# A transformer tower on one core: the order of the prologue's maxima, token values and low parts, and more constant products

## The edit

In the prologue TensorE's first two token-value products (`ev_product` 0 and 1 of the second sequence) move from ahead of the first score to behind scores 0 and 1, the other two and the mixing products move to later scores, and the counts of `keep_busy` between and behind the scores change. VectorE's low parts 2 and 3 of queries and keys move from behind maximum 20 to behind maxima 18 and 19.

```diff
             for n in range(MG, LEAD):
                 max_of(first, n)
-            for n in (2, 3):
-                qk_low(first, n)
+
+                if n >= LEAD - 3 and n < LEAD - 1:
+                    qk_low(first, n - LEAD + 5)
...
             for j in range(ND):
                 tok_queries(second, j)
-            for i in range(ND):
-                ev_product(second, i, EV_FIRST)
             first("v_made", NT)
             first("qk_l", 2)
             for n in range(MG):
                 scores_for_max(0, 0, n, True)
 
-                if n in (2, 4):
-                    second("ev_made", n // 2)
-                    ev_product(second, n // 2 + 1, EV_FIRST)
-                elif n in (7, 8, 10, 11):
-                    j, part = divmod(n - 7, 3)
+                if n in (0, 1, 4, 6):
+                    i = (0, 1, 4, 6).index(n)
+                    if i >= ND:
+                        second("ev_made", i - 1)
+                    ev_product(second, i, EV_FIRST)
+                elif n in (9, 10, 12, 13):
+                    j, part = divmod(n - 9, 3)
                     if not part:
                         second("hot_made", NT)
                         second("ev_made", ND + j + 1)
                     mix_part(second, j, part, MIX_FIRST)
                 else:
                     keep_busy(7, 1)
-            keep_busy(7, 3)
+            keep_busy(7, 5)
             turn_max(first, 0)
             scores_for_max(0, 0, MG)
-            keep_busy(7, 2)
+            keep_busy(7, 3)
             first("max_l", 1)
             for n in range(MG + 1, LEAD):
                 scores_for_max(0, 0, n)
-                keep_busy(7, 1)
+                keep_busy(7, 3 if n + 1 < LEAD else 1)
```

## The computation

```python
def _L0_tok_ref(idx, v, Wk, Wq, Wv):
    e = one_hot(idx, 256)
    K = einsum('ts,bsv->btv', pos_embd, e) @ Wk.T        # pos_embd: Toeplitz, lower triangle
    Q = e @ Wq.T
    attention = where(causal, einsum('btv,bsv->bts', Q, K), 0)
    return einsum('bts,bsv->btv', attention, e @ Wv.T) + 0.001
def _L0_attn_ref(x, qkv_w, qkv_b, out_w, out_b):
    q, k, v = split(x @ qkv_w.T + qkv_b)                 # 16 heads of 16
    attn = softmax(einsum('bnhd,bmhd->bhnm', q, k) / 4)
    return einsum('bhnm,bmhd->bnhd', attn, v) @ out_w.T + out_b
h = _L0_tok_ref(x, ...)
h = h + _L0_attn_ref(layernorm(h), ...)
h = h + _L0_ffn_ref(layernorm(h), ...)                   # gelu(x W1 + ...) W2 + ...
```

## Baseline

| | |
|---|---|
| median of 3 runs | 494.06 us (493.67 to 494.55) |
| the profiled execution | 494.4 us, span in the trace 492.6 us |
| TensorE (PE) busy | 471.5 us, 96% of the span |
| VectorE (DVE) busy | 335.5 us, 68% |
| ScalarE (ACT) busy | 275.5 us, 56% |
| chain that ended last | PE 87%, DVE 7%, ACT 3% |
| mean granted TensorE clock | 0.991 of full |

### Profiler output for the unedited kernel

The page is one execution under the profiler, slowest core; times in us unless marked ns, Lnnn a source line. Parts: engine busy times, 40 slices in busy tenths (PEclk is TensorE's granted clock), DMA queues, the critical chain, the costliest instruction groups (busy, mean ns, idle before and its releaser), DMA issues.

```text
span 492.6 us, 7241 instructions
## 1 busy us (share of the span) xinstructions
PE 471.5 (96%) x2665; PEld 330.3 (67%) x2665; DVE 335.5 (68%) x727; ACT 275.5 (56%) x502; POOL 62.6 (13%) x88
## 2 busy tenths in 40 slices
PE   4989899999999999999999999999999999998995
PEld 3877545575878855576878855566878855535685
DVE  3674977745877887745877887745877987715624
ACT  6566347675354377675353377675353377684441
POOL 3119000000300320001300320001300320001200
PEclk9999979999999999999999999999999999999999
DMA  7509024000450244000350244000350144000001
GB/s 213 204 13 116 24 43 67 1 3 23 72 57 0 38 74 67 1 3 23 69 61 1 36 74 65 3 1 23 68 62 1 33 77 65 3 1 2 0 1 43
DMA packets 14850, 21.32 MB, mean 43 GB/s; under 512 B 3168, under 2 KB 7136, under 8 KB 14816
## 3 DMA queue, kind: packets, MB, share of 16 engines
q1 hardware_dynamic: 14528, 20.61, 23.8%
q10 hardware_dynamic: 288, 0.26, 0.2%
HBM read 5.92 MB, written 2.10 MB: 16 GB/s over the span
## 4 chain that ended last, share of the span: by engine, by line
PE 87%; DVE 7%; ACT 3%; DMA 1%; issue 1%; SPq 0%; DVEq 0%; POOL 0%
PE bank L1155 13%; PE bank L1166 13%; PE bank L1077 11%; PE bank L1350 10%; PE bank L1339 10%; PE bank L953 8%; PE bank L1058 5%; DVE row_max L704 4%; PE bank L977 3%; PE bank L1254 2%; PE bank L971 2%; PE bank L993 2%; PE bank L1182 1%; PE bank L1041 1%; PE bank L1345 1%; PE bank L1321 1%
## 5 line engine op out<-in xcount | busy, mean ns | idle before, releaser
L704 DVE TENSOR_REDUCE row_max<-bank 128x1 f32<-128x512 f32 x256 | 163.3, 684 | 49.1 <-PE bank L1077 47.9
L509 ACT ACTIVATE probs<-bank 128x512 f32<-128x512 f32 x256 | 138.4, 603 | 71.5 <-PE bank L1155 70.9
L1077 PE MATMUL bank<-k_stack,q_stack 80*128 80x512 f32 x256 | 106.1, 421 | 1.9 <-DVE row_max L704 1.0
L1155 PE MATMUL bank<-q_stack,k_stack 98*128 98x512 f32 x256 | 100.7, 432 | 0.5 <-ACT probs L509 0.2
L1155 PEld LDWEIGHTS bank<-q_stack,k_stack 98*128 98x128 f32 x256 | 46.0, 191 | 58.9 <-ACT probs L509 35.4
L1166 PE MATMUL bank<-probs,v_ext 128*32 128x512 f32 x512 | 69.1, 612 | 0.7 <-ACT probs L509 0.7
L1077 PEld LDWEIGHTS bank<-k_stack,q_stack 80*128 80x128 f32 x256 | 48.8, 192 | 23.6 <-DVE row_max L704 15.3
L1350 PE MATMUL bank<-w_h,hot 128*128 128x272 f32 x256 | 57.1, 289 | 0.0
L1350 PEld LDWEIGHTS bank<-w_h,hot 128*128 128x128 f32 x256 | 43.6, 189 | 1.2 <-ACT hot L547 0.9
L365 POOL TENSOR_TENSOR rstd<-var_eps,minus_half 128x2 f32<-128x2 f32 x16 | 11.5, 721 | 252.9 <-DVE var_eps L655 252.9
L1350 PE MATMUL bank<-w_l,hot 128*128 128x272 f32 x128 | 36.9, 288 | 0.0
(11 more groups left out here) (178 smaller groups left out, 767.1 us busy)
## 6 DMA issues: line engine op xcount, KB each, us to landing
k_stack<-qk_h SPq DMA_DIRECT2D x32, 128.0 KB, 3.9
q_stack<-qk_h SPq DMA_DIRECT2D x32, 128.0 KB, 4.9
k_stack<-qk_l SPq DMA_DIRECT2D x16, 128.0 KB, 4.4
q_stack<-qk_l SPq DMA_DIRECT2D x16, 128.0 KB, 5.3
out_dram<-h SPq DMA_DIRECT2D x14, 128.0 KB, 4.0
probs<-in_idx_dram SPq DMA_DIRECT2D x5, 256.0 KB, 3.2
probs<-in_wqkvT_dram SPq DMA_DIRECT2D x1, 768.0 KB, 7.6
probs<-in_w2T_dram SPq DMA_DIRECT2D x1, 768.0 KB, 8.6
```

The source lines that it names most:

```text
L509: act.activation(probs_ring[:, s % PROBS, i, :], bank[scoresT_bank(n)], ACT.Exp, scale=float(HD) ** -0.5).then_inc(S["exped"], 1)
L704: dve.reduce_max(row_max[:, g % 2, at:at + 1], bank[max_bank(n, first)], axis=AX.X)\
L1077: pe.matmul(bank[max_bank(n, first)], q_stack[0:80, g % SLOTS, at + P * i:at + P * (i + 1)], k_stack[0:80, g % SLOTS, at:at + T], start=Tr ...
L1155: pe.matmul(bank[scoresT_bank(n)], k_stack[0:STK, g % SLOTS, T * i + P * kb:T * i + P * (kb + 1)], q_stack[0:STK, g % SLOTS, T * i:T * (i ...
```

## On the chip

New time over old: 0.9959, so close to no change.

With the change the kernel takes 492.16 us (median of 22 runs, 490.02 to 494.11); the kernel before, run beside it, takes 493.83 us (22 runs, 491.21 to 497.95). The ratio is 0.9959, 95% interval 0.9940 to 0.9977: 2.0 us faster, somewhere between 1.1 and 3.0 us; the medians lie 1.7 us apart.

A forecast was written before the change was run, and what follows sets the result against it. The prediction took VectorE's maxima, then TensorE at half clock right behind them, to bound the path where the change acts. Its terms, 0.4 + 2.16 + 0.3, near 2.9 us saved, gave 491.2 us, range 490.0 to 493.6.

The forecast's parts named there:

- the added constant products keep the clock up: Behind the first sixteen scores: nine more fillers close most TensorE gaps, so the clock's fall at 64 us stays away.
- the sum: From prologue end into the first loop: 0.4 + 2.16 + 0.3, near 2.9 us gained, carried to the end.
- VectorE's lost wait of 2.16 us: In the loop of sequence 0: VectorE's wait of 2.16 us before 70.49 us goes.
- 0.3 us of TensorE work behind it: Behind VectorE's wait before 70.49 us: an estimated 0.3 us of TensorE work goes with it.
- the first maximum come only 0.4 us earlier: End of prologue: first maximum, at 45.13 us before, comes some 0.4 us earlier, part of it expected lost to fillers.
- free for the loop's maxima 0.4 us earlier: End of prologue: low parts, 1.40 us for two, fill VectorE's waiting time, freeing it some 0.4 us earlier.
- the gain of 2.9 us: Whole kernel: near 2.9 us saved, carried to the end because every later sequence follows in order.
- The way to slower: At the first scores: clock falls anyway, seven net fillers stand in front, adding 1.6 us, 495.7 us; slower's chance 0.06.

## Afterwards

### Why the prediction was right on the cause, and where its sum was off

The main cause of the measured gain of 2.0 us (ratio 0.9959, 0.9940 to 0.9977) is that a fall of TensorE's granted clock to half, at the start of the first attention loop, no longer happens. It costs 2.19 us in the one pair of executions that prices it. Both have the old order, one with the fall and one without (the latter of a kernel with eight more constant products some 25 us earlier), and the stretch from the first row maximum to the low part of the second group's maxima, which holds nearly all that the change touches, took 28.41 and 26.22 us. The whole change takes 26.25 us for that stretch. So, by the traces, the change is worth what the fall costs, and next to nothing in an execution that has none. The runs agree as far as so few can: those with a mean granted clock of 0.999 took 490.86 and 491.08 us in the kernel before, and 490.02 to 491.16 us with the whole change (three runs).

Point by point:

- That the added constant products keep the clock up: right. In none of the four traces that have them does the clock fall there, with TensorE busy 6.00 of 6 us from 54 to 60 us; it falls in three of the four without them. Over the runs the mean clock is 0.9925 to 0.9949 in the kernels with the products and 0.9873 to 0.9895 in those without. The two new orders of work without the products took 1.0004 (0.9970 to 1.0037) of the time before, and the clock fell, for some 10 us in place of 6.8. The Trainium skill (TensorE: Matmul & The Clock Gate, Part 1: The HAM clock gate) calls the gate's watch on activity free-running, not started by the kernel. The traces agree as far as they go: TensorE was busy the same 4.71 of 6 us ahead of it in both executions of the old order, and only one fell.
- That the fall happens in every execution, which the sum took for granted: it does not. Two of 28 runs of the kernel before have a mean clock of 0.999, which leaves no room for a fall of 6.8 us.
- That the fall costs less than half its length, priced at VectorE's lost wait of 2.16 us and 0.3 us of TensorE work behind it, 2.46 us together: nearly right, it measured 2.19. In the execution of the old order without the fall VectorE's wait was 0.46 us in place of 2.16, not nothing, and the ten maxima ahead of it took 6.06 us in place of 6.52. The Trainium skill (TensorE: Matmul & The Clock Gate, Terms) puts the penalty at about the throttled time times one minus the clock's share, which for the 6.8 us from 63.9 to 70.7 us (the prediction read the end as 70.4) gives an estimate of 3.4 us; the measured 2.19 us decides. VectorE's maxima paced the loop for most of that time: from 61.8 to 68.3 us VectorE waited only 0.16 us.
- That the first score would still wait for the transfer of its stack, and the first maximum come only 0.4 us earlier: the wait is there (0.32 us with the whole change, 1.24 us when an earlier lull is filled as well). Counted from the issue of that transfer, the first maximum stood at 45.13 - 38.52 = 6.61 us before, at 6.42 us with both orders and no added products, and at 6.82 and 6.67 us with the whole change, without and with the earlier lull filled. That is 0.2 us earlier at best and 0.2 us later at worst.
- That VectorE, with the low parts of the last queries and keys moved ahead of the last maxima of the prologue, would be free for the loop's maxima 0.4 us earlier: this is the term that was mis-sized. It measured nothing. With no fall on either side the old order takes 26.22 us for the stretch and the new one 26.25. Moved by itself, a low part between two maxima held up the bank of TensorE's last score of the prologue, a wait of 1.21 us in place of 0.55. The added products cost 0.37 us in the traces when they are put in alone (26.59 us), and the two orders only pay that back.
- That the gain of 2.9 us arrives in full: it did not, 2.0 us did. Without the 0.4 us, and with 2.19 in place of 2.46 us, the sum is 2.2 us, and the fall need not happen in every execution. Over the runs the mean granted clock went from 0.9892 to 0.9949. One fall of 6.8 us at half clock takes 3.4 of 492.6 us, 0.0069, so the rise of 0.0057 is about eight tenths of such a fall per execution; this is an estimate, as the mean counts every fall in the program. Within one kernel, time went with the mean clock by some 0.26 us for each 0.001 (a straight line through all runs, with an offset for each kernel), so the rise accounts for about 1.5 of the 2.0 us, by the same kind of estimate.
- The way to slower, in which the clock falls all the same and 1.6 us of added products stand in front of the scores: its condition did not come, as the clock stayed up, and the products cost 0.37 us in the traces.

One thing stays open: what the two new orders add once the products are there. The added products alone took 0.9988 (0.9965 to 1.0011) of the time before, no gain clear of noise, although the clock did not fall in their trace. With the earlier lull filled in both, the added products with the old orders ran 1.14 us above the whole change by the medians (493.01 and 491.87 us, single runs from 491.52 to 497.97 and from 491.04 to 493.98), of which the traces show 0.34 us. Falls of the clock that the traces did not catch are hardly the reason there, since the mean clocks of the two are alike, 0.9935 and 0.9933. The rest is within what these runs scatter, or the orders save more behind the products than one trace shows; no run here tells which.

### What to carry to other kernels

A stretch in which TensorE is four fifths busy can still cost it its clock some microseconds later, so look for the slices at half clock and then for the lull ahead of them; products of constants in that lull cost little by the trace (0.37 us for nine here) against the fall (2.19 us), but the runs with them alone showed no clear gain, so time them together with the order of the work around them. Price a fall by the wait that it leaves on the engine that sets the pace, not by its length. And when single runs of one kernel spread by 4 us, compare traces over the stretch that the change touches, from one marker to another, and the mean clock over all runs.

### What the runs showed of the hardware that was not expected

The clock fell at 63.9 us although from 54 us on no gap of TensorE was longer than 0.55 us by the timeline (busy 4.71 of 6 us from 54 to 60 us), and with the same instructions in the same rhythm from the first score on it did not fall in another execution. The mean granted clock of one kernel ran from 0.976 to 0.999 over 28 runs of the kernel before, with times from 490.70 to 497.12 us.
